# Stage borders of an eight-stage attention kernel: loads issued earlier, first normalisations moved into the stage in front, a second normalisation delayed by one group

### What does this kernel compute?

```python
x  = x + attn64(LN(x), LN(x), rel_bias)                 # "sa":  16 heads of 64, self
x  = x + attn64(LN(x), LN(ctx), rel_bias)               # "ca":  16 heads of 64, cross
h  = relu(LN(x) @ ff_w1 + b1);  f = h @ ff_w2 + b2      # "dff": of the same x that "dsa" reads
r  = x + attn16(LN(x), LN(x), causal & padding mask)    # "dsa": 16 heads of 16, self
r  = r + attn16(LN(r), LN(ctx))                         # "ded": 16 heads of 16, cross
x  = r + f
x  = x + rel_attn64(x, ctx, positions, segments)        # "xl":  16 heads of 64, cross, shifted scores
y  = LN(x)                                              # "xff"
x  = LN(y + relu(y @ W1 + b1) @ W2 + b2)
x  = x + attn16(rms(x), rms(ctx), key mask)             # "rms": 16 heads of 16, cross
out = rms(x)
```

### Which lines change?

Loads: the first padding mask and ded's first context are issued before the wait for the end of ca instead of after the stores of dff; the five row loads of xff are issued before xl's shifts instead of after xl's last batch, and two of them go to another buffer (`ffo`) than before (`tb`); the first context and key mask of rms are issued after xl's last context has been used. Normalisations: the first group's normalisation and turn of a feed stage are made in the last batch of the attention stage in front (turned into bank `psJ[0]`), and the first batch's normalisation and mask of dsa and rms in the last group of the feed stage in front. The two banks of the output products change places (`psF`), so that the bank that the next stage writes first is read out first. In xff, `second_norm` of a group is made one group later, behind the first normalisation of the next group. Group 0 of a feed stage is now peeled off the loop.

```diff
@@ -352,7 +352,7 @@
         four = psS4[:, :].rearrange("p (g k) -> p g k", g=4)
 
         psA = {16: psO_bank[:, D:D + S], 64: psT[0][:, NC * S:(NC + 1) * S]}
-        psF = [psO, psJ[NJ - 1]]
+        psF = [psJ[NJ - 1], psO]
 
 
         sk_sa = nc.dram_tensor("skew_sa", [H, S, US], F32, kind="Internal").ap()
@@ -443,7 +443,7 @@
         fxT = ffx[:, 0:448].rearrange("p (k n) -> p k n", k=KD)
         hT = ffx[:, 448:2240].rearrange("p (t n) -> p t n", t=FT)
         posin = ffx[:, 0:1024].rearrange("p (c f) -> p c f", c=4)
-        gain_bias2 = [tb[0:S, k, 0:D] for k in range(2)]
+        gain_bias2 = [ffo[0:S, k, :] for k in range(2)]
         PCH = [P, P, P, U - 3 * P]
 
         rel_ca = ffo[:, :, :].rearrange("p g d -> p (g d)")[0:H, 0:U]
@@ -494,6 +494,14 @@
 
         def xs(b):
             return X[0:S, bass.ds(b * D, D)]
+
+        def feed_after(s):
+
+            return {"ca": STAGES[2], "xl": STAGES[6]}.get(s.name)
+
+        def heads_after(s):
+
+            return {"dff": STAGES[3], "xff": STAGES[7]}[s.name]
 
         def job_done(eng, s, bb, *jobs):
 
@@ -520,10 +528,10 @@
             if eng is nc.sync and not isinstance(b, int):
                 carry_wait(eng)
 
-        def over_groups(eng, s, first, body):
-
-            first()
-            with eng.Fori(0, s.loops - 1) as g:
+        def over_groups(eng, s, body):
+
+            body(0, False)
+            with eng.Fori(1, s.loops - 1) as g:
                 body(g, False)
             body(s.loops - 1, True)
 
@@ -691,6 +699,15 @@
                     sp.dma_start(ff_dram[bass.ds(g * GB + j, 1)].rearrange("b s d -> s (b d)"),
                                  ffo[0:S, j, :]).then_inc(sems[f"f_store{j}"], 16)
 
+            def pads(b):
+
+                wait(sp, dsa, "mask", b - 1, 1) if not isinstance(b, int) or b else None
+                sp.dma_start(mu8[0:S, 0:S], io["pad_u8"][bass.ds(b, 1), :].to_broadcast([S, S])).then_inc(s_pad, 16)
+
+            pads(0)
+            wait(sp, ca, "c_ready", B - 1, 1)
+            ctx_in(ded, 0, True)
+
             wait(sp, ca, "final", B - 1, 1)
             for name, src in zip(range(4), ("Wq", "Wk", "Wv")):
                 wload(w["xl"][name], io["L2_xattn_" + src], s_wxl)
@@ -709,13 +726,6 @@
                 wload(qkvo["rms"][k], io["L3_xattn_" + n], s_wr)
             row("ded", 0, "L1_xattn_ed_bproj", 0)
 
-            def pads(b):
-
-                wait(sp, dsa, "mask", b - 1, 1) if not isinstance(b, int) or b else None
-                sp.dma_start(mu8[0:S, 0:S], io["pad_u8"][bass.ds(b, 1), :].to_broadcast([S, S])).then_inc(s_pad, 16)
-
-            ctx_in(ded, 0, True)
-            pads(0)
             with sp.Fori(1, B) as b:
                 pads(b)
 
@@ -756,18 +766,20 @@
             wait(sp, ded, "final", B - 1, 1)
             wload(w["xff"][0], io["L2_xattn_W1"], s_wxf)
             wload(w["xff"][1], io["L2_xattn_W2"], s_wxf)
-            shifts(0, True)
-            with sp.Fori(1, B - 1) as b:
-                shifts(b, True)
-            shifts(B - 1, False)
-
-            row("xg", 0, "L2_xattn_ln1_gamma", 0, (sems["final"], due(xl, "final", B - 1, 1)))
+            row("xg", 0, "L2_xattn_ln1_gamma", 0)
             row("xg", 1, "L2_xattn_ln1_beta", 0)
             row_b2 = ROWS.index("L2_xattn_b2")
             load(xb[0:S, :], io["rows"][row_b2:row_b2 + 1, :].to_broadcast([S, D]), s_row["xb2"])
             for k, name in enumerate(("L2_xattn_ln2_gamma", "L2_xattn_ln2_beta")):
                 r = ROWS.index(name)
                 load(gain_bias2[k], io["rows"][r:r + 1, :].to_broadcast([S, D]), s_row["xg2"])
+            shifts(0, True)
+            with sp.Fori(1, B - 1) as b:
+                shifts(b, True)
+            shifts(B - 1, False)
+
+            j = xl.index["C", 1]
+            wait(sp, xl, f"job_ready{j % xl.nj}", B - 1, j // xl.nj + 1)
 
             def keys_in(b):
                 if not isinstance(b, int) or b:
@@ -852,6 +864,8 @@
                     for i in range(H if s else FROM + 1):
                         if i == 3 and upcoming and upcoming[0].norm != "raw":
                             power(*upcoming)
+                        if i == 3 and s and not upcoming and feed_after(s):
+                            power(feed_after(s), 0)
                         if i == FROM + 2 and s.name != "xl":
                             residual(s, b)
                         for s_, b_, h in shifts_of(s, b, before, upcoming, i):
@@ -866,17 +880,22 @@
                 over_batches(pool, s, first, turn)
 
             def feed(s):
-                def first():
-                    power(s, 0)
+                def second_power(g):
+
+                    wait(pool, s, "n_var", g, 1)
+                    nc.gpsimd.tensor_tensor(rst[0:S, GB:2 * GB], var[0:S, GB:2 * GB], half[0:S, 0:GB], ALU.pow).then_inc(sems["n_rstd"], 1)
 
                 def body(g, last):
                     if not last:
                         power(s, g + 1)
-                    if s.name == "xff":
-                        wait(pool, s, "n_var", g, 1)
-                        nc.gpsimd.tensor_tensor(rst[0:S, GB:2 * GB], var[0:S, GB:2 * GB], half[0:S, 0:GB], ALU.pow).then_inc(sems["n_rstd"], 1)
-
-                over_groups(pool, s, first, body)
+                    if s.name == "xff" and not (isinstance(g, int) and g == 0):
+                        second_power(g - 1)
+                    if last:
+                        power(heads_after(s), 0)
+                        if s.name == "xff":
+                            second_power(g)
+
+                over_groups(pool, s, body)
 
             def attn16(s):
 
@@ -936,7 +955,7 @@
                             residual(s, b)
 
                 def first(s):
-                    power(s, 0)
+                    pass
 
                 over_batches(pool, s, first, turn)
 
@@ -1141,6 +1160,8 @@
                 def turn(s, b, before, upcoming):
                     for i in range(H if s else FROM + 1):
                         jobs = [j for j in jobs_of(s, b, upcoming, i)]
+                        if i == 1 and not s and feed_after(before[0]):
+                            feed_turned(feed_after(before[0]), 0, psJ[0])
                         if s:
                             exp(s, b, i)
                         if upcoming and upcoming[0] is not s and upcoming[0].split and i < 2 * KD:
@@ -1158,15 +1179,17 @@
 
                 over_batches(act, s, first, turn)
 
+            def feed_turned(s, g, bank):
+
+                gn = "L1_xattn_ln3_g" if s.name == "dff" else "L2_xattn_ln1_gamma"
+                bn = "L1_xattn_ln3_b" if s.name == "dff" else "L2_xattn_ln1_beta"
+                wait(act, s, "f_turned", g, 1)
+                for k in range(KD):
+                    last = copy(fxT[:, k, :], bank[:, k * GB * S:(k + 1) * GB * S], scale=v_(gn, k), bias=v_(bn, k))
+                last.then_inc(sems["f_turned_out"], 1)
+
             def feed(s):
-                gn, b1 = ("L1_xattn_ln3_g", "L1_xattn_ff_b1") if s.name == "dff" else ("L2_xattn_ln1_gamma", "L2_xattn_b1")
-                bn = "L1_xattn_ln3_b" if s.name == "dff" else "L2_xattn_ln1_beta"
-
-                def turn(g):
-                    wait(act, s, "f_turned", g, 1)
-                    for k in range(KD):
-                        last = copy(fxT[:, k, :], psT[0][:, k * GB * S:(k + 1) * GB * S], scale=v_(gn, k), bias=v_(bn, k))
-                    last.then_inc(sems["f_turned_out"], 1)
+                b1 = "L1_xattn_ff_b1" if s.name == "dff" else "L2_xattn_b1"
 
                 def body(g, last):
                     for t in range(FT):
@@ -1174,9 +1197,9 @@
                         nc.scalar.activation(hT[:, t, :], psJ[t % 2][:, 0:GB * S], ACT.Relu,
                                              bias=v_(b1, t)).then_inc(sems["f_hid_out"], 1)
                     if not last:
-                        turn(g + 1)
-
-                over_groups(act, s, lambda: turn(0), body)
+                        feed_turned(s, g + 1, psT[0])
+
+                over_groups(act, s, body)
 
             for s in STAGES:
                 (feed if s.kind == "feed" else attn if s.hd == 64 else attn16)(s)
@@ -1326,14 +1349,23 @@
                     wait(dve, s, "mask_in", b, 16)
                     nc.vector.tensor_scalar(mcur[0:S, :], mu8[0:S, :], BIG, BIG, ALU.mult, ALU.subtract).then_inc(sems["mask"], 1)
 
+            def norm_first(s):
+
+                for part in range(4):
+                    stats(s, 0, part)
+                normed(s, 0, 0)
+                if not s.self_kv:
+                    normed(s, 0, 1)
+                if s.bias == "keys":
+                    dve.wait_ge(s_km, 16)
+                    copy(kmk[0:CW, :], km8[0:CW, :]).then_inc(s_km, 1)
+                    dve.wait_ge(s_km, 17)
+                    key_column(s, 0)
+                mask_now(s, 0)
+
             def attn16(s):
                 if s.name == "dsa":
                     dve.wait_ge(s_vz1, 1)
```

(116 more changed lines are left out.)

### What did one profiled run look like?

The page is one execution under the profiler, slowest core; times in us unless marked ns, Lnnn a source line. Parts: engine busy times, 40 slices in busy tenths (PEclk is TensorE's granted clock), DMA queues, the critical chain, the costliest instruction groups (busy, mean ns, idle before and its releaser), DMA issues.

```text
span 1890.7 us, 44522 instructions
## 1 busy us (share of the span) xinstructions
PE 1639.0 (87%) x12684; PEld 1222.3 (65%) x12684; DVE 1018.0 (54%) x3550; ACT 893.1 (47%) x2785; POOL 670.9 (35%) x972
## 2 busy tenths in 40 slices
PE   4899989999999894778999889999999996868886
PEld 3677767777777583555666656666666664746664
DVE  1444455555555412875777455555555554457765
ACT  1444444444444331445666455555555552236664
POOL 0222222222222201554555354545454552024433
PEclk8899999999999996987999899999999998989998
DMA  7910003000000112000000143324343431000000
GB/s 181 187 35 0 0 9 126 9 8 8 8 8 0 66 41 72 1 1 22 23 20 14 56 131 98 107 84 127 98 111 93 126 108 45 0 19 19 18 12 20
DMA packets 72665, 99.94 MB, mean 53 GB/s; under 512 B 10264, under 2 KB 69502, under 8 KB 72062
## 3 DMA queue, kind: packets, MB, share of 16 engines
q1 hardware_dynamic: 72574, 98.78, 19.1%
HBM read 63.20 MB, written 35.56 MB: 52 GB/s over the span
## 4 chain that ended last, share of the span: by engine, by line
PE 33%; issue 10%; DVE 6%; ACT 5%; DMA 3%; POOL 2%; DVEq 1%; SPq 0%; ACTq 0%; POOLq 0%
PE ps_job L1673 11%; PE ps_four L1673 7%; DMA skew_xl<-bd_stage 3%; PE ps_out L1822 3%; PE ps_four L1786 2%; PE ps_turned L1802 2%; PE ps_turned L1913 2%; PE ps_turned L1932 2%; ACT v L1033 2%; PE ps_four L1905 1%; PE ps_out L1946 1%; ACT w L965 1%; PE ps_out L1673 1%; POOL bd_stage L828 1%; DVE kT L1202 1%
## 5 line engine op out<-in xcount | busy, mean ns | idle before, releaser
L863 POOL TENSOR_SCALAR probs<-probs,rr 112x375 f32<-112x375 f32 (+1 forms) x384 | 203.0, 529 | 643.8 <-DVE rr L1504 643.8
L1129 ACT ACTIVATE probs<-biased,mx 112x375 f32<-112x375 f32 (+1 forms) x384 | 205.5, 535 | 401.5 <-DVE mx L1499 381.9
L1202 DVE COPY probs_T<-ps_turned 125x336 f32<-125x336 f32 (+1 forms) x384 | 162.5, 423 | 142.3 <-PE ps_turned L1913 139.7
L895 POOL TENSOR_SCALAR v<-v,rr 112x375 f32<-112x375 f32 x256 | 148.9, 600 | 214.1 <-DVE rr L1366 214.1
L1499 DVE CUSTOM_DVE_ANT_0 biased<-ps_four,w 112x375 f32<-112x375 f32 x256 | 138.7, 542 | 143.0 <-PE ps_four L1905 141.4
L1033 ACT ACTIVATE v<-w,mx 112x375 f32<-112x375 f32 x256 | 154.2, 607 | 96.0 <-DVE mx L1355 95.7
L828 POOL TENSOR_TENSOR bd_stage<-bd_stage,content_mask 112x486 f32<-112x486 f32 x128 | 167.9, 1330 | 87.7 <-DVE bd_stage L1305 87.7
L1913 PE MATMUL ps_turned<-ident,probs 112*125 112x112 f32 (+1 forms) x896 | 172.7, 286 | 19.7 <-ACT att_T L965 18.6
L1913 PEld LDWEIGHTS ps_turned<-ident,probs 112*125 112x125 f32 (+1 forms) x896 | 123.6, 182 | 62.2 <-issue 29.2
L1905 PE MATMUL ps_four<-kT,qz 64*112 64x375 f32 (+1 forms) x768 | 144.9, 455 | 10.6 <-DVE mx L1499 10.6
L1932 PE MATMUL ps_turned<-probs_T,v 125*64 125x112 f32 (+1 forms) x1792 | 130.0, 272 | 0.0
(11 more groups left out here) (237 smaller groups left out, 3815.1 us busy)
## 6 DMA issues: line engine op xcount, KB each, us to landing
skew_xl<-bd_stage SPq DMA_DIRECT2D x128, 212.6 KB, 2.8
w<-skew_xl SPq DMA_DIRECT2D x128, 164.1 KB, 2.7
ctx_in<-in_ctx SPq DMA_DIRECT2D x32, 375.0 KB
skew_ca<-ff_out SPq DMA_DIRECT2D x1, 3402.0 KB, 38.6
w<-skew_ca SPq DMA_DIRECT2D x1, 2625.0 KB, 24.1
region_b<-in_L_xattn_sa_wkv SPq DMA_DIRECT2D x1, 2048.0 KB, 9.9
region_a<-in_L_xattn_ca_wkv SPq DMA_DIRECT2D x1, 2048.0 KB, 30.0
region_b<-in_L_xattn_ff_w SPq DMA_DIRECT2D x2, 1024.0 KB, 6.4
```

The source lines that it names most:

```text
L863: nc.gpsimd.tensor_scalar(pb[0:S, k, 0:s.NK], pb[0:S, k, 0:s.NK], rr[0:S, k:k + 1], 1.0, ALU.mult, ALU.mult).then_inc(sems["normed"], 1)
L895: nc.gpsimd.tensor_scalar(pb8[0:S, k, :], pb8[0:S, k, :], rr8[0:S, k:k + 1], 1.0, ALU.mult, ALU.mult).then_inc(sems["normed"], 1)
L1129: nc.scalar.activation(pb[0:S, k, 0:s.NK], tb[0:S, i % 2, 0:s.NK], ACT.Exp, bias=mx[0:S, k:k + 1], scale=-1.0, accum_out=rs[0:S, k:k + 1]) ...
L1202: return nc.vector.tensor_copy(out, in_)
```

### How fast was the old version?

| | |
|---|---|
| time, median of 3 runs | 1891.42 us (1885.86 to 1899.47) |
| profiled execution: its own time, its span | 1892.81 us, 1890.7 us |
| granted TensorE clock, mean | 0.945 of full speed |
| PE busy | 1639.0 us (87%) |
| DVE / ACT / POOL busy | 1018.0 / 893.1 / 670.9 us |
| dff: last product of ca to last output product | 651.49 to 715.59 us of the span |
| xff: last product of xl to last output product | 1584.18 to 1660.55 us |
| distance of two groups' hidden products, dff | 13.97 us (673.59 to 687.56) |
| the same, xff | 17.03 us (1612.42 to 1629.45) |
| dsa: first and second mask operation of VectorE | 734.22 and 753.88 us |
| dsa: wait of VectorE for the first mask's load | 17.9 us |
| granted clock, 652 to 658 / 714 to 742 / 1585 to 1597 / 1660 to 1670 | 0.69 / 0.59 / 0.55 / 0.73 |

### Did it help?

New time over old: 0.9658, so faster.

| | before | after |
|---|---|---|
| time, median | 1895.37 us (1885.86 to 1899.47, 4 runs) | 1826.95 us (1825.97 to 1830.68, 4 runs) |
| ratio, 95% interval | | 0.9658 (0.962 to 0.9695) |
| profiled execution, its span | 1892.81, 1890.7 us | 1826.97, 1825.2 us |
| granted TensorE clock, mean | 0.945 | 0.966 |
| PE busy (12,684 instructions in both) | 1639.0 us | 1618.6 us |

The account below looks back on a forecast made before the run. TensorE, busy 87% of the span, was taken to set the end, with its gaps on the path. Gaps of 53.9 us, plus 3.1 and perhaps 2 for clock, less 3, gave 56 us: 1835 us, range 1825 to 1852.

Parts of the forecast that it names:

- The gaps at the stage borders: TensorE's idle time at ca to dff 5.8 us, dff to dsa 21.0, xl to xff 12.1, xff to rms 8.9, all removed.
- inside xff: Second normalisation delays two turns by 3.3 us each; groups take 17.03 us against 13.97 in dff, so two give 6.1.
- The way to the other side: Dsa's first wait moves to its second batch and VectorE's extra work stretches feed groups and last batches: 1912 us, slower 0.01.
- the second padding mask: In dsa, behind dff's stores and 2 MB of weights; needed about 733 us, wait of no more than a few us.
- VectorE's work of a group: In xff, with the second normalisation moved, it still fits in 14 us, though barely.
- The additional work: Extra work in the last batches and handovers: 3 us taken off the gain, an estimate.
- the first hidden products: At the start of dff and xff: 8.02 and 7.85 us at low clock against 6.36 later, so 3.1 us more gain.
- the first batches of dsa and rms: Low clock left behind by the gaps there: perhaps 2 us more gain.

### Why was the prediction right, and which terms were off?

**The gaps at the stage borders were worth their full length.** The forecast added up TensorE's idle time at four borders and inside xff: 5.8 + 21.0 + 12.1 + 8.9 + 6.1 = 53.9 us. The traces show 5.95 + 21.16 + 12.25 + 9.06 us gone at the borders, and the distance of two groups of xff back from 17.03 to 13.97 us twice, 6.1 more: 54.5 us of the 65.5 that the span fell. TensorE now begins dff, dsa, xff and rms with no idle time in front. This is the main cause of the measured outcome, 1895.37 to 1826.95 us.

**Waiting for loads was the largest single part of it.** With the earlier loads alone the kernel took 1865.34 us against 1892.54, and TensorE's gap ahead of dsa shrank from 20.99 to 3.10 us, that ahead of xff from 12.08 to 5.77: 24.2 us of gaps. The mask is 12 KB, but it was issued behind the stores of dff and 2 MB of weights, and VectorE waited 17.9 us for it.

**Moving the normalisations gave the other 30 us of gaps.** With those of dsa and rms put back behind the border, TensorE waited 2.7 and 8.4 us again and the kernel took 1848.39 us; with those of dff and xff put back, gaps of 5.70 and 5.29 us returned and it took 1845.53 us. With the second normalisation of xff put back in place, two waits of 3.19 and 3.31 us returned and it took 1838.43 us. The gaps add up: 24.2 + 11.1 + 11.0 + 6.5 = 52.8 us. The differences of the medians do not (27.2, 21.4, 18.6 and 11.5 make 78.7 us, against 68.4), as each holds some difference of clock too.

**The way to the other side opened by 1.2 us only.** The forecast named the second padding mask, still behind the weights, as what might turn the gain into a wait one batch later, and allowed a few microseconds. VectorE waited 2.04 us for it, and TensorE reached the scores behind it 6.34 us after the batch's first turn instead of 5.16. The size came out, but by two errors that cancel: the forecast expected the mask to be needed at about 733 us and to land "roughly when the first one landed", which was 733.97 us. It took off only the 21 us ahead of dsa and not the 5.8 ahead of dff. VectorE stood ready at 723.85 us, and the mask was there at 725.89, since the stores of dff, behind which it is issued, ended earlier too. The forecast also said that VectorE's work of a group would barely fit in the 14 us of a group of xff. No turn waits, and there is more room than that: VectorE is busy 7.52 of 13.97 us in an inner group and 9.28 of 14.07 in the last (window, busy us of PE, PEld, DVE, ACT, POOL, granted clock, DMA share, GB/s):

```profile
1580.75:1594.72 13.97, 13.74 (x69) 11.63 (x68) 7.52 (x24) 4.48 (x10) 1.39 (x2) 1.00 0.00 0
1594.72:1608.79 14.07, 13.53 (x67) 11.25 (x65) 9.28 (x34) 3.58 (x8) 1.70 (x2) 1.00 0.04 7
```

**The additional work cost 4.0 us, where the forecast took off 3.** From one and the same output products to the end of ca's last batch it is 54.55 to 54.56 us in the five profiles without the feed stage's normalisation in that batch, and 55.35 to 55.36 in the three with it: 0.8 us. For the last batch of xl it is 47.71 to 47.74 us in four of the five without it (the fifth, 50.38, ran part of this batch at a low clock) and 50.92 in each of the three with it: 3.2 us. There VectorE does the normalisation ahead of the attention's own work, and TensorE, which does not wait at these three places in the kernel before, waits (the changed kernel):

```profile
1516.11 0.75 DVE L1576 BATCH_NORM_STATS2 st<-x 112x6 f32<-112x256 f32 x2
1517.01 0.25 DVE L1581 BATCH_NORM_AGGREGATE mv<-st 112x2 f32<-112x6 f32 x2 [0.15 <-DVE st L1576]
1517.29 1.01 DVE L1584 TENSOR_SCALAR var<-mv 112x2 f32<-112x2 f32 x1
1518.21 0.54 DVE L1524 CUSTOM_DVE_ANT_0 biased<-ps_four,w 112x375 f32<-112x375 f32 x1
...
1518.91 0.89 PE L1949 MATMUL ps_four<-kT,qz 64*112 64x375 f32 x4 [0.97 <-DVE mx L1524]
1520.64 0.33 PE L1707 MATMUL ps_job<-seg_block,qs 128*112 128x4 f32 x2 [0.84 <-ACT qs L984]
...
1525.46 0.39 PE L1707 MATMUL ps_four<-ffx_halves,ctx_T_halves 128*125 128x256 f32 x1 [0.69 <-ACT bd_stage L984]
```

**More came off than the gaps, and it went with TensorE's clock.** The forecast gave 3.1 us for the first hidden products and perhaps 2 us for the first batches of dsa and rms, and took 3 us off for extra work: 2 us net. The remainder measured is 65.5 - 54.5 = 11.0 us, and that after 4.0 us for the additional work and 1.2 for the mask. Of it the first hidden products are 1.66 and 1.49 us (8.02 and 7.85 to 6.36), as forecast; rms and the end are 4.7 us shorter, dsa to xl 4.4 us shorter in spite of the 3.2 us of additional work and the mask, and the stretch up to ca's end is 1.45 us longer. The same instructions kept TensorE busy for 1618.6 us instead of 1639.0, at a mean granted clock of 0.966 instead of 0.945. In the windows view (stretch and its length, busy us and instructions of PE, PEld, DVE, ACT and POOL, then granted clock, DMA share and GB/s) the kernel before has

```profile
715.00:735.00 20.00, 0.59 (x3) 0.17 (x1) 1.27 (x5) 0.00 (x0) 0.00 (x0) 0.60 0.50 162
735.00:760.00 25.00, 18.57 (x115) 14.92 (x116) 12.81 (x32) 6.72 (x16) 10.09 (x12) 0.50 0.01 2
...
1665.00:1680.00 15.00, 7.36 (x25) 3.75 (x25) 4.71 (x19) 1.74 (x4) 1.00 (x1) 0.56 0.11 29
```

and the changed kernel

```profile
710.00:715.00 5.00, 3.38 (x32) 2.79 (x32) 1.82 (x4) 0.71 (x3) 0.58 (x1) 1.00 0.27 78
715.00:720.00 5.00, 2.58 (x22) 1.91 (x23) 4.69 (x13) 1.32 (x3) 2.78 (x4) 0.71 0.92 302
720.00:730.00 10.00, 8.07 (x60) 6.47 (x59) 5.36 (x14) 3.34 (x8) 5.12 (x6) 0.50 0.31 98
...
1605.00:1630.00 25.00, 18.83 (x136) 12.85 (x135) 17.25 (x65) 10.63 (x33) 6.64 (x10) 1.00 0.07 19
```

In the kernel before, the clock stood at half, which is 1.2 GHz, from the idle time ahead of dsa until 760 us. In the changed kernel dsa starts at full clock, 2.4 GHz, and falls to half within its first batch, in which TensorE never stood idle for more than 1.8 us at a time; rms starts and stays at full. The batch from first to second turn took 11.25 us instead of 13.97 in dsa and 19.23 instead of 21.62 in rms; dsa's second batch is 1.1 us longer (16.26 against 15.19), which is the mask. The Trainium skill, page "TensorE: Matmul & The Clock Gate", section "What's actually happening", describes a gate with these two levels, set by how busy TensorE has lately been. The traces agree on the idle stretches (0.50 from 720 to 730 us in the kernel before, with no product in them), and show half clock also in light batches where the records have TensorE busy for 18.6 of 25 us.

**How much of this belongs to the change stays partly open.** Two parts follow the gaps in all eight profiles: the first hidden products of dff took 6.36 to 6.47 us in the five profiles with work of TensorE in front of them and 8.01 to 8.04 in the three with the gap, and the first batch of dsa took 11.15 to 12.86 us in the five in which TensorE was busy up to it or nearly so, and 13.75 to 13.97 in the three with a gap of 2.7 us or more. These two and the first hidden products of xff, 1.66 + 1.49 + 2.72 = 5.9 us, are what the runs tie to the gaps; the forecast had allowed 5.1 for the clock. The other 10 us or so that came off are not tied to them. The 2.4 us of the first batch of rms are among those: this batch began without idle time in two further kernels, and took 24.47 us at a granted clock of 0.72 in the one and 22.04 at 0.85 in the other, longer than the 21.62 of the kernel before. The short batch was the luck of this profile. Nor can dsa to xl be assigned as a whole: that stretch took 834.7 to 849.4 us in the eight profiles of this study, and the shortest (clock 0.97 there, against 0.95 in the kernel before) was that of a kernel with all the waits of before. With the gaps of the kernel before filled by throwaway products that ended inside them, the waits unchanged, ten runs had a median of 1887.15 us beside 1896.29, ratio 0.996 (0.9928 to 0.9993). So part of the cost of a gap is not the wait but the slow clock behind it, by the interval between 1 and 14 us for all four.

### What carries over to other kernels?

Where one engine is busy for nearly the whole span, list its idle time at each border between stages and what ended it: those gaps came off in full here, and a sum made from them was within 1 us of what the traces show for them. Then price the work where it goes: the same normalisation cost 0.8 us in the last batch of ca and 3.2 in that of xl, where it stood ahead of work that TensorE waits for. Issue a small load when its buffer comes free, not where its stage stands in the program, since in a queue that works in order it waits for every store and weight in front; then ask the same of the second such load, with all the gaps in front of it taken off. Count a little on top for TensorE's clock behind a gap, give it a range, and do not read one batch of one profile as its size, as it differs from run to run.

### What did the runs show of the hardware that was not expected?

- Full clock was lost again in dsa's light first batch. With TensorE kept busy by throwaway products up to 1.4 us before dsa's first turn, the first eight projection records took 1.15 us and, 4 us later, the next eight of the same shape took 2.05 us.
- One kernel scatters with the clock: 13 runs of the kernel before took 1879.96 us (mean granted clock 0.953) to 1907.52 us (0.935), and the first batch of rms took 19.2 to 25.4 us in eight profiles, at a granted clock of 1.00 to 0.62.
- A wait of 3.3 us inside xff had no slow products behind it in the profile of the kernel before, and in another run of nearly the same program was followed by 6.05 us for output products that take 3.62.
- One fp32 product of 128x128 by 128x112 took 0.2245 us at full clock and stands as two records in the trace (130 products, 260 records, 29.18 us); a fill sized at 0.144 us for each product, the time of one record of dsa's first projections, was about 1.6 times too long.
